# First layer norm's sums on ScalarE, time-first bonus on GpSimd, top three groups by search and replacement

### Which function is being tuned?

```python
def _wkv_step(carry, kv_t):              # k = layernorm(x), v = ctx; per channel
    aa, bb, pp = carry
    kt, vt = kv_t
    ww = u + kt                          # u is time_first
    q = jnp.maximum(pp, ww)
    e1 = jnp.exp(pp - q)
    e2 = jnp.exp(ww - q)
    y_t = (e1 * aa + e2 * vt) / (e1 * bb + e2)
    ...                                  # new aa, bb, pp

x = x + wkv(time_decay, time_first, layernorm(x), ctx)
h = layernorm(x)
scores = softmax(h @ gate.T)                              # (T, 64)
group_scores = scores.reshape(T, 8, 8).max(axis=-1)
_, gidx = top_k(group_scores, 3)
...                                                       # scores outside the three groups become 0
topk_w, topk_i = top_k(tmp_scores, 6)
x = x + experts(h, topk_i, topk_w) + shared(h)
```

### Which lines change?

The first norm of sequences 1 to 7 no longer uses `bn_stats` on VectorE. ScalarE makes a pass over the sequence with a row sum (`first_sums`) and one with a row sum of squares around the mean (`first_squares`), and GpSimd works out the mean, then the reciprocal deviation and the shift (`norm_first`). Sequence 0 keeps the old way. VectorE forms the difference `kb - pp` in one instruction instead of four, and GpSimd adds `ufirst` and bounds the result in four instructions instead of one; the lower bound goes. The choice of three groups out of eight, which compared all pairs of groups and counted, becomes a sorted search (`max`), a copy of sentinels over places 4 to 8, and a replacement (`match_replace`) in each of the two tiles.

```diff
+            def norm_first(n, k):                       # GpSimd, in place of norm(mv1, ...)
+                pool.wait_ge(S["xsum_ready"], n)
+                hold(pool)
+                nc.gpsimd.tensor_scalar(nmean1[:, :], xsum[:, :], -1.0 / D, None, ALU.mult).then_inc(S["nmean1_ready"], 1)
+                pool.wait_ge(S["xsq_ready"], n)
+                hold(pool)
+                nc.gpsimd.tensor_scalar(ve[:, :], xsq[:, :], 1.0 / D, EPS, ALU.mult, ALU.add).then_inc(S["pool_step"], 1)
+                pool.wait_ge(S["pool_step"], 8 + 2 * k + 1)
+                nc.gpsimd.tensor_tensor(rstd1[:, :], ve[:, :], mhalf[:, :], ALU.pow).then_inc(S["pool_step"], 1)
+                pool.wait_ge(S["pool_step"], 8 + 2 * k + 2)
+                nc.gpsimd.tensor_tensor(shift1[:, :], nmean1[:, :], rstd1[:, :], ALU.mult).then_inc(S["rstd1_ready"], 1)
...
                 pool.wait_ge(S["a_ready"], i + 1)
                 hold(pool)
-                nc.gpsimd.tensor_scalar(d3[:, :, :], d3[:, :, :], FAR, NEG, ALU.min, ALU.max).then_inc(S["d3_ready"], 1)
+                for g in range(DC):
+                    r = nc.gpsimd.tensor_scalar(d3[:, g, :], d3[:, g, :], ufirst[:, g:g + 1], FAR, ALU.add, ALU.min)
+                r.then_inc(S["d3_ready"], 1)
...
+            def first_sums(n):                          # ScalarE
+                act.wait_ge(S["x_in"], 16 * (n + 1))
+                hold(act)
+                for t in range(NT):
+                    c = nc.scalar.activation(kn[:, t, :], xall[...], ACT.Copy, accum_out=xsum[:, t:t + 1])
+                c.then_inc(S["xsum_ready"], 1)
+            def first_squares(n):
+                act.wait_ge(S["nmean1_ready"], n)
+                hold(act)
+                for t in range(NT):
+                    c = nc.scalar.activation(kn[:, t, :], xall[...], ACT.Square, bias=nmean1[:, t:t + 1], accum_out=xsq[:, t:t + 1])
+                c.then_inc(S["xsq_ready"], 1)
...
                 nc.scalar.activation(e2b[:, :, 1:PAD], e2b[:, :, 1:PAD], ACT.Exp).then_inc(S["inject_ready"], 1)
+                if not last:
+                    if any_yet(16 * i):
+                        act.wait_ge(S["h_out"], 16 * i)
+                    act.wait_ge(S["k_tr"], i + 1)
+                    first_sums(i + 1)
                 if some:
                     softmax_exp(i - 1)
                 if has_two_before(i):
                     token_numbers(i - 2)
+                if not last:
+                    first_squares(i + 1)
...
-                V.tensor_tensor(ggt[:], each(gm[:, :, :], GROUPS), own(gm, GROUPS), ALU.is_gt)
-                V.tensor_tensor(geq[:], each(gm[:, :, :], GROUPS), own(gm, GROUPS), ALU.is_equal).then_inc(S["route_step"], 1)
-                V.tensor_tensor(geq[:], geq[:], tri[...], ALU.mult).then_inc(S["route_step"], 1)
-                V.tensor_tensor(ggt[:], ggt[:], geq[:], ALU.add).then_inc(S["route_step"], 1)
-                V.tensor_reduce(gcnt[:, :, :], ggt[:], AX.X, ALU.add).then_inc(S["route_step"], 1)
-                V.tensor_scalar(gcnt[:, :, :], gcnt[:, :, :], float(TOPG), None, ALU.is_lt).then_inc(S["route_step"], 1)
+                for t in range(NT):
+                    r = V.max(g8[:, t, :], gm[:, t, 0:GROUPS])
+                r.then_inc(S["route_step"], 1)
+                V.tensor_copy(g8[:, :, TOPG:GROUPS], gm[:, :, GROUPS:2 * GROUPS - TOPG]).then_inc(S["route_step"], 1)
+                for t in range(NT):
+                    dve.wait_ge(S["route_step"], ROUTE_STEPS * j + 5 + t)
+                    hold(dve)
+                    V.match_replace(out=gleft[:, t, :], in_to_replace=g8[:, t, :], in_values=gm[:, t, :],
+                                    imm_value=-8.0).then_inc(S["route_step"], 1)
+                V.tensor_scalar(gcnt[:, :, :], gleft[:, :, 0:GROUPS], -7.0, None, ALU.is_lt).then_inc(S["route_step"], 1)
...
-                for g in range(DC):
-                    r = V.scalar_tensor_tensor(d3[:, g, :], kb[:, g, 1:PAD], ufirst[:, g:g + 1], pp[:, g, 0:SEQ], ALU.add, ALU.subtract)
-                r.then_inc(S["a_ready"], 1)
+                V.tensor_tensor(d3[:, :, :], kb[:, :, 1:PAD], pp[:, :, 0:SEQ], ALU.subtract).then_inc(S["a_ready"], 1)
...
-                if not last:
-                    dve.wait_ge(S["x_in"], 16 * (i + 2))
-                    hold(dve)
-                    bn_stats(i + 1, 0)
-                    bn_stats(i + 1, 1).then_inc(S["stats_step"], 1)
                 route(row_maximum)
-                if not last:
-                    aggregate(mv1, "stat1", 2 * i + 2)
```

More of the change, by code:

```diff
@@ L111, in build @@
         st6 = sbf("st6", [P, NT, 6])
+        xsum = sbf("xsum", [P, NT])
+        xsq = sbf("xsq", [P, NT])
+        nmean1 = sbf("nmean1", [P, NT])
         mv1 = sbf("mv1", [P, NT, 2])
@@ L127, in build @@
         iota_c = sbf("iota_c", [P, CAP], BF16)
-        tri = sbf("tri", [P, GROUPS, GROUPS])
         pid1 = sbf("pid1", [P, 1])
@@ L135, in build @@
         ex = sbf("ex", [P, NT, EXP])
-        gm = sbf("gm", [P, NT, GROUPS])
-        ggt = sbf("ggt", [P, NT, GROUPS, GROUPS])
-        geq = sbf("geq", [P, NT, GROUPS, GROUPS])
+        gm = sbf("gm", [P, NT, 2 * GROUPS - TOPG])
+        g8 = sbf("g8", [P, NT, GROUPS])
+        gleft = sbf("gleft", [P, NT, 2 * GROUPS - TOPG])
         gcnt = sbf("gcnt", [P, NT, GROUPS])
@@ L242, in build @@
             wkv_step route_step stats_step held relu_done
-            stat1 rstd1_ready kn_ready k_tr kb_ready pp_ready d1_ready d2_ready d3_ready decay_ready inject_ready injv_ready
+            stat1 xsum_ready nmean1_ready xsq_ready rstd1_ready kn_ready k_tr kb_ready pp_ready d1_ready d2_ready d3_ready decay_ready inject_ready injv_ready
             a_ready x_ready den_ready vb_done n_done z_done t_ready ln_ready r0_ready yT_ready y_tr ctx_in
@@ L421, in _ @@
             nc.gpsimd.memset(ones[:, :], float(EXP)).then_inc(S["pool_step"], 1)
-            nc.gpsimd.memset(tri[:, :, :], 1.0).then_inc(S["pool_step"], 1)
             nc.gpsimd.memset(last_slot[:, :], 0.0).then_inc(S["pool_step"], 1)
@@ L430, in _ @@
             nc.gpsimd.memset(mone[:, :], -1.0).then_inc(S["pool_step"], 1)
-            pool.wait_ge(S["pool_step"], 9)
+            pool.wait_ge(S["pool_step"], 8)
             nc.gpsimd.affine_select(out=ident[:, :], in_=ident[:, :], compare_op=ALU.not_equal, fill=1.0, base=0,
@@ L436, in _ @@
                                     pattern=[[1, P]], channel_multiplier=-1)
-            nc.gpsimd.affine_select(out=tri[:, :, :], in_=tri[:, :, :], compare_op=ALU.is_gt, fill=0.0, base=0,
-                                    pattern=[[1, GROUPS], [-1, GROUPS]], channel_multiplier=0)
             for n, row in enumerate((SB - 1, P - 1)):
@@ L463, in norm @@
                 nc.gpsimd.tensor_tensor(ve[:, :], mv[:, :, 1], eps_t[:, :], ALU.add).then_inc(S["pool_step"], 1)
-                pool.wait_ge(S["pool_step"], 9 + 2 * k + 1)
+                pool.wait_ge(S["pool_step"], 8 + 2 * k + 1)
                 nc.gpsimd.tensor_tensor(rstd[:, :], ve[:, :], mhalf[:, :], ALU.pow).then_inc(S["pool_step"], 1)
-                pool.wait_ge(S["pool_step"], 9 + 2 * k + 2)
+                pool.wait_ge(S["pool_step"], 8 + 2 * k + 2)
                 nc.gpsimd.tensor_tensor(shift[:, :], nmean[:, :], rstd[:, :], ALU.mult).then_inc(S[ready], 1)
             norm(mv1, rstd1, shift1, "stat1", "rstd1_ready", 0, 0)
+            def norm_first(n, k):
[5 more added lines that the diff above has]
+                nc.gpsimd.tensor_scalar(ve[:, :], xsq[:, :], 1.0 / D, EPS, ALU.mult, ALU.add).then_inc(S["pool_step"], 1)
+                pool.wait_ge(S["pool_step"], 8 + 2 * k + 1)
+                nc.gpsimd.tensor_tensor(rstd1[:, :], ve[:, :], mhalf[:, :], ALU.pow).then_inc(S["pool_step"], 1)
+                pool.wait_ge(S["pool_step"], 8 + 2 * k + 2)
+                nc.gpsimd.tensor_tensor(shift1[:, :], nmean1[:, :], rstd1[:, :], ALU.mult).then_inc(S["rstd1_ready"], 1)
             for r in range(TOK, ROWS, P):
@@ L503, in step @@
                 if not is_last(i):
-                    norm(mv1, rstd1, shift1, "stat1", "rstd1_ready", i + 1, 2 * i + 1)
+                    norm_first(i + 1, 2 * i + 1)
                 if not some:
@@ L639, in normalise @@
                 c.then_inc(S[ready], 1)
+            def first_sums(n):
+                act.wait_ge(S["x_in"], 16 * (n + 1))
+                hold(act)
+                for t in range(NT):
+                    c = nc.scalar.activation(kn[:, t, :], xall[:, bass.ds(NT * n + t, 1), :].rearrange("p a d -> p (a d)"),
+                                             ACT.Copy, accum_out=xsum[:, t:t + 1])
+                c.then_inc(S["xsum_ready"], 1)
+            def first_squares(n):
+                act.wait_ge(S["nmean1_ready"], n)
+                hold(act)
+                for t in range(NT):
+                    c = nc.scalar.activation(kn[:, t, :], xall[:, bass.ds(NT * n + t, 1), :].rearrange("p a d -> p (a d)"),
```

(42 more changed lines are left out.)

### Where does the old version spend its time?

How to read it: one execution, slowest core, us unless ns; L and a number is a source line. 1 busy time by engine, 2 the same in 40 slices (tenths; PEclk the granted TensorE clock), 3 DMA queues, 4 the chain that set the end, 5 groups by cost and what they waited for, 6 DMA issues and landing times.

```text
span 1132.9 us, 19542 instructions
## 1 busy us (share of the span) xinstructions
PE 1009.5 (89%) x6055; PEld 917.6 (81%) x6055; DVE 908.1 (80%) x1428; ACT 732.4 (65%) x1147; POOL 563.4 (50%) x623
## 2 busy tenths in 40 slices
PE   0468889879889799999999999999999999999955
PEld 0367777768777699999999999999999999999942
DVE  6899999999965568887887888788788878878733
ACT  2637555554643467877877787787778778777720
POOL 5544555545323325465555545554754555556240
PEclk9989998899899899999999999999999999999997
DMA  8112212221223769999999999999999999899548
GB/s 298 60 38 76 77 58 56 76 67 30 56 92 118 264 205 265 272 275 274 272 270 278 265 273 277 271 265 277 275 268 267 277 277 265 269 275 272 135 57 316
DMA packets 83325, 228.28 MB, mean 201 GB/s; under 512 B 11233, under 2 KB 11361, under 8 KB 83169
## 3 DMA queue, kind: packets, MB, share of 16 engines
q1 hardware_dynamic: 58688, 168.85, 44.7%
q0 software_dynamic: 24608, 59.08, 23.8%
HBM read 188.22 MB, written 39.67 MB: 201 GB/s over the span
## 4 chain that ended last, share of the span: by engine, by line
PE 67%; DVE 21%; issue 6%; ACT 2%; DMA 2%; POOL 2%; DVEq 0%; SPq 0%; POOLq 0%; ACTq 0%
PE bank L1520 22%; PE bank L1533 14%; PE bank L1562 11%; PE bank L1564 7%; PE bank L1510 2%; PE bank L1384 2%; DVE pp L1058 2%; DMA y_rows<-rows,si 2%; PE bank L1601 1%; PE bank L1399 1%; DVE slot1h L1052 1%; DVE st L868 1%; PE bank L1511 1%; PE bank L1542 1%; DVE bb L1086 1%
## 5 line engine op out<-in xcount | busy, mean ns | idle before, releaser
L561 POOL DMA_INDIRECT y_rows<-rows,si x128 | 223.8, 1749 | 290.3 <-issue 208.5
L1520 PE MATMUL bank<-whi_gu,xp 128*128 128x352 f32 x1024 | 262.9, 330 | 0.0
L1192 DVE TENSOR_TENSOR wlo_gu<-raw_gu,whi_gu 128x1408 fp32r<-128x1408 f32 x126 | 203.8, 1618 | 31.3 <-ACT whi_gu L737 31.3
L1520 PEld LDWEIGHTS bank<-whi_gu,xp 128*128 128x128 f32 x1024 | 182.0, 190 | 0.0
L737 ACT ACTIVATE whi_gu<-raw_gu 128x1408 fp32r<-128x1408 f32 x126 | 170.2, 1377 | 0.8
L1533 PE MATMUL bank<-whi_gu,xp 128*128 128x352 f32 x512 | 165.7, 326 | 3.0 <-DVE xp L1270 3.0
L1520 PE MATMUL bank<-wlo_gu,xp 128*128 128x352 f32 x512 | 165.9, 324 | 0.0
L1533 PE MATMUL bank<-wlo_gu,xp 128*128 128x352 f32 x512 | 165.4, 325 | 0.0
L1562 PE MATMUL bank<-whi_d,hp 128*128 128x512 f32 (+1 forms) x384 | 155.9, 406 | 2.1 <-DVE rows L1308 2.1
L547 POOL DMA_INDIRECT xg<-hx_rows,gi x96 | 103.2, 1075 | 49.6 <-POOL gi L543 29.0
L1384 PE MATMUL bank<-hT_hi,sgu_hi 128*128 128x256 f32 x352 | 104.8, 298 | 12.3 <-DVE th L882 11.6
(11 more groups left out here) (220 smaller groups left out, 2521.5 us busy)
## 6 DMA issues: line engine op xcount, KB each, us to landing
raw_gu<-in_wgu SPq DMA_DIRECT2D x126, 704.0 KB, 5.5
raw_d<-in_wd SPq DMA_DIRECT2D x64, 512.0 KB, 4.3
raw_d<-in_wd SPq DMA_DIRECT2D x64, 192.0 KB, 5.5
xall<-in_x SPq DMA_DIRECT2D x8, 512.0 KB, 4.2
v<-in_ctxv SPq DMA_DIRECT2D x8, 512.0 KB, 3.3
xall<-in_ctxt POOLq DMA_DIRECT2D x8, 512.0 KB, 5.6
hx_rows<-kn SPq DMA_DIRECT2D x8, 512.0 KB, 2.8
y_rows<-xall SPq DMA_DIRECT2D x8, 512.0 KB, 3.6
```

Source lines behind the costliest of these rows:

```text
L561: pool.indirect_dma_start(out=y_dram[:, :], out_offset=bass.IndirectOffsetOnAxis(ap=si[s][h][:, :], axis=0), in_=from_rows, in_offset=None ...
L1192: V.tensor_tensor(wlo_gu[s][:, n * k:n * (k + 1), :], raw_of(e, s)[:, n * k:n * (k + 1), :], whi_gu[s][:, n * k:n * (k + 1), :].bitcast(F3 ...
L1520: r = mm(GA[:, q, 0:M], part_a(xp[of], P, k, s, half), w[s][:, k, q * M:(q + 1) * M], start=(k == 0 and n == 0), stop=(k == DC - 1 and n = ...
```

### How long did it take before?

| what | value |
|---|---|
| time, median of three runs | 1136.13 us |
| the profiled execution's own time | 1134.53 us |
| its span in the profile | 1132.9 us |
| PE (TensorE) busy | 1009.5 us, 89% |
| DVE busy | 908.1 us, 80% |
| ACT busy | 732.4 us, 65% |
| POOL busy | 563.4 us, 50% |
| chain that ended last, by engine | PE 67%, DVE 21%, issue 6% |

### Did it help?

Run time went up by 0.85%.

| what | before | after |
|---|---|---|
| time, median of four runs | 1135.87 us (1135.32 to 1136.32) | 1145.23 us (1145.01 to 1147.27) |
| ratio, with 95% interval | | 1.0085 [1.0073, 1.0097] |
| the profiled execution's own time | 1134.53 us | 1147.27 us |
| its span | 1132.9 us | 1145.6 us |
| DVE busy | 908.1 us | 892.3 us |

A forecast was written before the change was run, and what follows sets the result against it. VectorE was taken to pace the front; of about 1.9 us a step saved there, ScalarE's chain left 1.2 us in six or seven steps, about 8 us. Forecast 1128.5 us, between 1121 and 1137 us.

The forecast's parts named there:

- What bounds the front: Front, steps of about 39.6 us: VectorE sets the pace, busy 37.85 of 39.50 us, ScalarE 22.58, GpSimd 21.00.
- the 1.3 us counted for the statistics: VectorE, front: losing the first norm's statistics, half of L868's 2.6 us, saves 1.3 us a step.
- What is added falls on ScalarE: Front: added work is two ScalarE passes of 1.52 us and four accumulator reads of 0.19 us, 3.8 us at most.
- The strongest way to the other side: Front: scans block squares, mean, deviation, `kn`; `kn` 2 us late, seven steps lose 1 us each, 1143 us; slower: chance 0.14.
- ScalarE's chain caps the gain: Front: `product(0)` waits for a SiLU after `kn`, logarithm, exponential and table load; only 1.2 of 1.9 us a step counts.
- its 1.9 us: VectorE, front: about 1.9 us a step saved by the statistics, the one-pass difference and the group instructions.
- The gain of the norm and the groups: Front: 1.2 us gained in six or seven steps, about 8 us, which the expert loop keeps.
- The group choice: VectorE, front: five group instructions of some 0.29 us become shorter but more ones; 0.4 us a step allowed.
- VectorE's difference in one pass: VectorE, front: four L1063 instructions, 1.7 us, become one pass over as many elements; 0.2 us a step allowed.

The follow-up runs named there:

- e2b: Not a run: a buffer, the second input of VectorE's scan L1086 (`bb<-e1b,e2b`) in the profile of the kernel before; it has no measured time or ratio of its own.

### Why was the prediction wrong?

The forecast was 1128.5 us (1121 to 1137 us), faster; the kernel took 1145.23 us, slower by 0.85% [0.73%, 0.97%].

**What bounds the front: right.** VectorE, busy 37.85 of 39.50 us, set the steady step. When only the first norm's sums left it for ScalarE, the step fell from 39.63 to 38.11 us, more than the 1.3 us counted for the statistics: their `aggregate` went too (0.16 us on VectorE's timeline), and VectorE's sum L1118, no longer beside a GpSimd addition, took 1.23 us on average instead of 1.53.

**"What is added falls on ScalarE": this step failed, and it is the main cause.** The change also puts work on GpSimd: the time-first bonus, which VectorE had added within its difference. The sum had a term for what GpSimd's bound replaces on VectorE and none for what GpSimd does in its place. Adding the per-partition column `ufirst` and bounding took GpSimd 4.98 us a step, where bounding between two constants had taken 1.04. GpSimd was busy only 21.00 of 39.50 us, and that share hid the matter: behind the bound in its list stand the last two of the subtractions that split the shared expert's hidden rows into a high and a low part, and TensorE's down projection waits for them. That wait grew from 5.9 to 17.4 us in four steps. The step rose from 39.63 to 40.91 us, paced by this loop through VectorE's difference, GpSimd and TensorE. With this part alone in the kernel before, the time was 1144.72 us (ratio 1.0086 [1.0069, 1.0103]); with this part alone undone in the changed kernel, it was 1131.6 us (0.9962 [0.9948, 0.9976]). Inside the changed kernel the bonus's move thus costs 13.6 us net (1131.6 to 1145.23 us), of which 1.8 us lie ahead of the third sequence's scan (86.91 us against 85.15), and the rest of the change gains 4.2. With the two splits moved ahead of the additions, and nothing left out, the kernel took 1135.87 us (1.0005 [0.9995, 1.0014]): 9.4 of the 13.6 us go through that order in GpSimd's list.

The length goes mostly with the form of the instruction, not with there being four. With two constants (min and max) in the same four instructions, and so with the bonus left out of the result, each took 0.40 us (1.79 us for the four, against 1.04 for one) instead of 1.26 with a column and a constant (add and min), and the time was 1131.23 us. Whether the column or the operation makes the difference is open. The Trainium skill, page "GPSIMD Engine Reference", section "Engine selection", calls one-input elementwise work on GpSimd roughly line-rate. The trace agrees for the single instruction with two constants (1.04 us for 1024 elements a partition, where VectorE's difference of the same size takes 1.21) and does not for the one with a column (1.26 us for 256).

**The strongest way to the other side: slower came, but not by that way.** The prediction had squares, mean, deviation and `kn` standing in one row and `kn` 2 us late. In the steady step of the changed kernel ScalarE's gap ahead of `kn` shrank from 3.17 to 1.58 us, and with the norm's move alone the kernel took 1131.71 us (0.9957 [0.9941, 0.9974]). The row does cost where ScalarE has nothing to fill it with: in step 0 of that kernel `kn` came 2.5 us later, since ScalarE stood 5.56 us waiting for GpSimd's mean.

**"ScalarE's chain caps the gain": no cost in the steady step.** The prediction took 0.7 of its 1.9 us off because VectorE's `product(0)` waits for a SiLU that ScalarE reaches late. That SiLU came just in time: with constants in the four GpSimd instructions it ended at 228.40 us and VectorE took up the product at 228.51 us with no idle time before it. The step of that kernel was 37.92 us, 1.7 us shorter than before the change.

**The gain of the norm and the groups: right in kind, nearly twice too large.** The prediction counted 1.2 us in six or seven steps, about 8 us. Without the bonus's move 4.2 us were gained (1135.77 to 1131.6 us). The steady step gained 1.4 us (39.63 to 38.25 us). That this is near 1.2 is in part luck: the norm brought 1.5 us where 1.3 were counted, the groups nothing where 0.4 were, and the 0.7 us taken off were not lost. The missing term is the start: VectorE's scan of the third sequence began at 85.15 us instead of 81.84. Of these 3.3 us, 0.4 us are there at the first sequence's scan already (15.29 us against 14.85); 1.9 us arise between the first and the second scan (29.37 us against 27.47), where the late `kn` lies; and 1.0 us between the second and the third (40.49 us against 39.52). With the group choice alone the first scan began at 15.25 us too, and the two stretches took 27.58 and 41.12 us, so the 1.9 us go with the norm, while the cause of the other two shares stays open; each stretch is read from one profile a kernel.

**The group choice: 0.4 us a step forecast, none found.** Alone it took 1137.15 us against 1136.47 for the kernel before (1.0004 [0.9994, 1.0013]), and steps of 39.61 against 39.63 us. Each new instruction is shorter (157 to 172 ns against 292), but there are more of them and each waits for the one before: in step 1 of that run, from the start of the groups' maxima to that of the kept scores it took 1.89 us (70.24 to 72.13) against 2.02 (68.66 to 70.68).

**VectorE's difference in one pass: 0.2 us forecast, 0.45 us found** (1.66 to 1.21 us). It was bought with 3.9 us of GpSimd (1.04 to 4.98 us).

### What carries over to other kernels?

When work moves to an engine that looks half idle, price the instruction there in the very form it will have, a column operand included, and then read what stands behind it in that engine's list and who waits for that: a busy share of 50% says nothing of either. If a long instruction has to stay on such an engine, place it behind the short ones that another engine waits for; here that alone took back 9.4 us. A move that fills gaps in the steady step can lose in the first step, where the work that fills the wait does not exist yet.

### What did the runs show of the hardware?

A GpSimd `tensor_scalar` of 128 x 256 float32 took 1.26 us on average with a column and a constant (add and min), 0.40 us with two constants (min and max); one of 128 x 1024 with two constants took 1.04 us.

GpSimd's instructions on two elements a partition wait out a scan of VectorE. Timeline of the kernel before, GpSimd and VectorE:

```profile
218.08 2.08 POOL L462 TENSOR_TENSOR nmean<-mv,mone 128x2 f32<-128x2 f32 x1 [5.46 <-DVE mv L874]
```

```profile
217.91 2.27 DVE L1086 TENSOR_TENSOR_SCAN bb<-e1b,e2b 128x1028 f32<-128x1028 f32 x1
```

Both end at 220.2 us, and outside a scan the same instruction took 0.20 us. A larger one was held up as well: the bounding instruction on 1024 elements a partition took 5.31 us (from 48.83 us) beside VectorE's subtractions with two inputs (48.55 to 53.24 us), where it took 1.04 us in the steady steps. The Trainium skill, page "SBUF — State Buffer", section "Who interferes with whom", has VectorE instructions with two inputs in SBUF contend with GpSimd instructions that read it, the later one blocked until the earlier ends; the trace agrees.

It works the other way round as well. VectorE's twelve one-hot instructions (`slot1h`, bfloat16 with a column operand) took 265 ns each before. VectorE's lines of the kernel before, 178.5 to 217.9 us:

```profile
L1052 DVE TENSOR_SCALAR slot1h<-iota_c,posel 128x192 bf16<-128x192 bf16 x12 | 2.2, 265 | 0.0
```

They took 374 ns each in the changed kernel, where the end of GpSimd's additions and the two splits ran beside them, 329 ns with the splits moved ahead, where only the additions did, and 267 ns with the additions' constants, where GpSimd had finished ahead of them: up to 1.0 us a step (2.24 to 3.25 us) lost by VectorE to GpSimd. The Trainium skill, in the same section of "SBUF — State Buffer", names `tensor_scalar` among the instructions that can take the shared ports. No run here shows whether these instructions did; that they were slower beside GpSimd is measured.
